# A graph attention kernel: TensorE turns the exponentials behind a step's projections instead of ahead of them

## Chip, cores and metric

One core of a Trainium2 chip runs the whole kernel. The metric is the device time of one execution in microseconds (us), given as the median of several runs. The trace and its rows come from one profiled execution.

## What is computed

Two layers (DEPTH = 2) of a graph attention network with two heads run over 3125 nodes of width 128 and 100000 edges. The edges are sorted by their target node. One layer of the reference, cut to what matters:

```python
def _gatv2(x, src, dst, Wl, bl, Wr, br, att, gat_b):
    xl = (x @ Wl + bl).reshape(n, HEADS, DIM)
    xr = (x @ Wr + br).reshape(n, HEADS, DIM)
    e = jax.nn.leaky_relu(xl[src] + xr[dst], NEG_SLOPE)
    score = jnp.einsum('ehd,hd->eh', e, att)
    smax = jax.ops.segment_max(score, dst, num_segments=n)
    ex = jnp.exp(score - smax[dst])
    denom = jax.ops.segment_sum(ex, dst, num_segments=n)
    alpha = ex / (denom[dst] + 1e-16)
    return jax.ops.segment_sum(xl[src] * alpha[..., None], dst, num_segments=n)
...
for i in range(DEPTH):
    h = _layer_norm(x, ln1_g[i], ln1_b[i])
    g = _gatv2(h, src, dst, ...)
    x = x + (g @ proj_W[i] + proj_b[i])
    h = _layer_norm(x, ln2_g[i], ln2_b[i])
    x = x + (jax.nn.gelu(h @ W1[i] + b1[i]) @ W2[i] + b2[i])
```

## The kernel before

**Units and steps.** The edges of a layer are cut into 391 units (NU) of 256 edges. Units go in steps of two (M = 2), so a layer has 196 steps (NO), numbered 0 to 195, and the last step holds the single unit 390. A function `edge_pass` holds the program of each engine for one layer and runs once per layer. The engines meet only through semaphores, and each engine executes its own list in order.

**What an edge step does on each engine.** GpSimd (POOL) fetches the table rows of the source nodes, `rows`, with two indirect transfers per unit (L969), so four in a step. A ring of 20 units (ROWS) holds them. The transfer for unit u waits until the sums of the step that used the place ten steps before are done. SyncE (SP) loads the other operands (`xrw`, `relb`). VectorE (DVE) makes the one-hot matrices `oh` of the next step (L1351), finds the running extreme of the scores (`low`, `nm`, `peak`, L1364 to L1382) and adds the sums into `acc` (L1454). ScalarE (ACT) applies the relu to `psum` and writes `lz` (L1209), takes the exponential `ex` (L1222), copies the turned weights to `wgt` (L1215), copies the scores to `hold_s` (L1230) and fills `lin` (L1237).

**TensorE's order.** TensorE runs five kinds of work in a step i of its main loop, for i from 0 to 194:

- `turn(i - 4)`, L1143: it transposes the exponentials `ex` of four steps before. It waits for `ex_ready`, which ScalarE signals in its own step i - 1.
- `late_work(i)`, L1168, L1172 and L1176: transposes and the second matmul of the node network, in only some of the steps.
- `project(u)` for both units of step i, L1091 and L1094: it waits for the unit's rows, its `xrw` and its one-hots, and writes the psum that the relu reads.
- `score(i - 1)`, L1066, L1071 and L1077, and then `total(i - 5)`, L1160, which multiplies `wgt` with `rows`.
- `node_work(i)`, L1109 to L1135: the node work on tiles of 128 nodes whose edges are all done. There are 25 tiles (NT), one after each eight steps.

From step 195 on a second loop runs with an order of its own (project, score, turn, total, late_work, node_work) for 24 more steps. There the last sums and the node network of the last tiles are finished. It stands the same before and after. This stretch is called the tail of a layer below, and the stretch ahead of it the main loop.

**Node work on ScalarE.** For each tile ScalarE needs a square root (L1274) and later a gelu (L1290). Their tables are not the exponential's, so each of them puts an ACT_TABLE_LOAD ahead of itself and another ahead of the next exponential (L1222). They stand between ScalarE's weigh and its exponential in that step.

Of the kernel before, what the change touches and what calls it, by code (L numbers as in the profile page):

```python
# [463 lines left out]
def hold(eng, semaphore, value, gate=None):  # L464


    if isinstance(value, int) and value <= 0:
        return
    eng.wait_ge(semaphore, value)
    if gate is not None:  # L470
        eng.sem_inc(gate)
# [306 lines left out]
def of_step(w):  # L778


    return [u for u in range(w * M, w * M + M) if 0 <= u < NU]
# [13 lines left out]
def edge_pass(nc, sb, sem, ps, wts, s, layer):  # L795
# [155 lines left out]
    def place(u):  # L951

        return u % (4 * M)

    def ring(u):

        return u // M % (ROWS // M)

    with nc.Block() as block:
# [98 lines left out]
        def _(pe):  # L1058
            def score(g):

                out = scores(g)
                n = len(of_step(g)) * HW
                hold(pe, held, g - 1)
                pe.wait_ge(lin_ready, g + 1)
                for t in range(K):
                    pe.matmul(out[0:n, t * P:t * P + P], lin[:, g % 2, t, 0:n], s["ident"][:, :], is_transpose=True,  # L1066
                              start=(t == 0), stop=False, skip_group_check=True)
                for u in of_step(g):
                    for h in range(H):
                        o = u % M * HW + h * W  # L1070
                        pe.matmul(out[o:o + W, 0:UE], s["mask_w"][:, h * W:h * W + W], oh[:, u % (3 * M), :],  # L1071
                                  start=False, stop=False, skip_group_check=True)
                pe.wait_ge(lz_ready, min(g * M + M, NU))
                for u in of_step(g):
                    for h in range(H):
                        o = u % M * HW + h * W
                        m = pe.matmul(out[o:o + W, 0:UE], w["att_w"][:, h * W:h * W + W],  # L1077
                                      lz[:, u % (2 * M), h * UE:h * UE + UE], start=False, stop=True, skip_group_check=True)
                m.then_inc(score_ready, 1)

            def project(u):

                z = ps[u % M]
                pe.wait_ge(rows_in[u % ROWS], (u // ROWS + 1) * (16 * K))
                pe.wait_ge(xr_in[place(u)], (u // (4 * M) + 1) * 16)
                pe.wait_ge(oh_ready, u // M + 1)
                hold(pe, lz_ready, u - M + 1)
                for h in range(H):
                    for t in range(K):
                        o = h * UE + t * P  # L1090
                        pe.matmul(z[:, o:o + P], rows[:, ring(u), t, u % M, h, 0:D], s["ident"][:, :], is_transpose=True,  # L1091
                                  start=(h == 0 and t == 0), stop=False, skip_group_check=True)
                for h in range(H):
                    m = pe.matmul(z[:, h * UE:h * UE + UE], xrw[:, place(u), h * D:h * D + D], oh[0:3 * W, u % (3 * M), :],  # L1094
                                  start=False, stop=(h == H - 1), skip_group_check=True)
                m.then_inc(z_ready, 1)
# [41 lines left out]
            def turn(g):  # L1138

                pe.wait_ge(ex_ready, g + 1)  # L1140
                hold(pe, wgt_ready, g)
                for t in range(K):
                    m = pe.transpose(ps[4][:, t * P:t * P + P], ex[:, g % 2, t * P:t * P + P], s["ident"][:, :])  # L1143
                m.then_inc(ex_turned, 1)

            def total(g):

                pe.wait_ge(wgt_ready, g + 1)
                if g < TAIL:
                    hold(pe, added, g)  # L1150
                else:
                    pe.wait_ge(lz_ready, NU)
                    hold(pe, added, g - 1)
                for u in of_step(g):
                    c = u % M * (D + 1)
                    for t in range(K):
                        for h in range(H):
                            o = t * HW + h * W
                            q = u % M * HW + h * W
                            m = pe.matmul(sum_bank(g)[o:o + W, c:c + D + 1], wgt[:, g % 2, t, q:q + W],  # L1160
                                          rows[:, ring(u), t, u % M, h, 0:D + 1], start=True, stop=True)
                m.then_inc(sums_ready, 1)

            def late_work(i):

                for t in nodes(i, 5):
                    pe.wait_ge(xn2_ready, t + 1)
                    pe.transpose(bank(t)[:, 0:P], xn2[t % 2][:, :], s["ident"][:, :]).then_inc(xn2_turned, 1)  # L1168
                for t in nodes(i, 13):
                    if not last:  # L1170
                        pe.wait_ge(xn1_ready, t + 1)
                        pe.transpose(bank(t)[:, 0:P], xn1[t % 2][:, :], s["ident"][:, :]).then_inc(xn1_turned, 1)  # L1172
                for t in nodes(i, 8):
                    pe.wait_ge(gelu_ready, t + 1)
                    for c in range(MLP // P):
                        m = pe.matmul(bank(t)[:, 0:D], ge[t % 2][:, c, :], w["w2"][:, c, :], start=(c == 0),  # L1176
                                      stop=(c == MLP // P - 1))
                    m.then_inc(down_ready, 1)

            for i in range(NO - 1):  # L1180
                if of_step(i - 4):
                    turn(i - 4)
                late_work(i)
                for u in of_step(i):
                    project(u)
                if of_step(i - 1):
                    score(i - 1)
                if of_step(i - 5):
                    total(i - 5)
                node_work(i)  # L1190
# [432 lines left out]
```

## Time and profile before

| | |
|---|---|
| median of 3 runs | 2196.34 us (2195.72 to 2197.27) |
| the profiled execution's own time | 2195.76 us |
| its span | 2194.1 us |
| mean granted TensorE clock | 0.894 |
| busy: PE, ACT, DVE, POOL | 78%, 67%, 56%, 70% |

The span runs from the first to the last instruction of the core, and 1.7 us of the execution's own time lie outside it. Busy shares are averages over the whole span. A row of the timeline gives the start, the duration, the engine, the line of the kernel and the tiles, and in brackets how long the engine had been idle and what released it.

### The profile page before, as it was taken

To read this page: it belongs to the slowest core of one execution; us is meant where nothing else is said; L and a number is where in the kernel's file an instruction comes from. 1 tells how busy PE (TensorE), PEld (TensorE's weight loads), DVE (VectorE), ACT (ScalarE), POOL (GpSimd) and SP (SyncE) were. 2 spreads that over 40 slices of the span, in tenths; PEclk is the share of its full clock that TensorE was granted. 3 is DMA by queue.
4 is the path that set the end of the run, shared out by engine and by line. 5 is a ranking of instruction groups with operands and counts; after the bars stand their busy time and mean duration, and the time that the engine had idled before them with its cause. 6 is when DMAs were issued, how large, how long until landed. Compare 5 with 4: busy or idle time off the path is not lost. (4 is left out here: it accounts for less than half of the span.)

```text
span 2194.1 us, 67356 instructions
## 1 busy us (share of the span) xinstructions
PE 1706.7 (78%) x19783; PEld 1308.7 (60%) x19783; DVE 1233.8 (56%) x5168; ACT 1462.3 (67%) x3260; POOL 1541.2 (70%) x1664
## 2 busy tenths in 40 slices
PE   2677887888888888888846778888887888778885
PEld 1355666666666666666534556666666666666664
DVE  7545565556565565556553455554655555555554
ACT  4455777777777777677634567677777776677674
POOL 3777777777777777777407777777777777777760
PEclk6888998999999999999977988998999899999896
DMA  4655556666666666665316556556556565565540
GB/s 114 202 157 152 158 162 165 168 161 170 162 165 165 162 171 165 161 169 164 100 37 171 153 148 167 158 154 164 156 155 165 153 166 160 149 167 158 151 132 9
DMA packets 236751, 332.74 MB, mean 152 GB/s; under 512 B 51010, under 2 KB 160490, under 8 KB 236394
## 3 DMA queue, kind: packets, MB, share of 16 engines
q0 software_dynamic: 75072, 208.30, 36.8%
q1 hardware_dynamic: 161322, 120.16, 18.5%
q8 instruction: 165, 2.70, 0.5%
q14 instruction: 192, 1.57, 0.2%
HBM read 308.02 MB, written 20.25 MB: 150 GB/s over the span
## 5 line engine op out<-in xcount | busy, mean ns | idle before, releaser
L969 POOL DMA_INDIRECT rows<-table,src_t x1564 | 1490.3, 953 | 483.7 <-issue 468.3
L1209 ACT ACTIVATE lz<-psum 128x512 f32<-128x512 f32 x782 | 467.0, 597 | 550.0 <-PE psum L1094 530.0
L1091 PE MATMUL psum<-ident,rows 128*128 128x128 f32 x3128 | 536.3, 299 | 111.5 <-DMA rows<-table,src_t 111.0
L1454 DVE SCALAR_TENSOR_TENSOR acc<-acc,keep,psum 128x129 f32 x782 | 273.0, 349 | 602.1 <-PE psum L1160 348.2
L1091 PEld LDWEIGHTS psum<-ident,rows 128*128 128x128 f32 x3128 | 409.8, 155 | 148.4 <-DMA rows<-table,src_t 139.3
L1143 PE MATMUL psum<-ident,ex 128*128 128x128 f32 x784 | 175.7, 308 | 292.6 <-ACT ex L1222 289.6
L1094 PE MATMUL psum<-oh,xrw 96*128 96x256 bf16 x1564 | 332.9, 297 | 0.0
L1143 PEld LDWEIGHTS psum<-ident,ex 128*128 128x128 f32 x784 | 87.3, 147 | 379.2 <-ACT ex L1222 347.7
L1160 PE MATMUL psum<-rows,wgt 128*32 128x129 f32 x6256 | 255.7, 285 | 5.3 <-DVE acc L1454 4.7
L1077 PE MATMUL psum<-lz,att_w 128*32 128x256 f32 x3128 | 257.2, 407 | 0.0
L1364 DVE TENSOR_REDUCE low<-hold_s 128x1 f32<-128x256 f32 x392 | 161.9, 413 | 164.1 <-ACT hold_s L1230 162.6
L1160 PEld LDWEIGHTS psum<-rows,wgt 128*32 128x32 f32 x6256 | 186.2, 116 | 103.2 <-issue 35.7
L1222 ACT ACTIVATE ex<-hold_s,peak 128x256 f32<-128x256 f32 x392 | 201.9, 515 | 66.7 <-DVE peak L1382 63.2
L1351 DVE TENSOR_SCALAR oh<-relb,win_col,less 128x256 bf16<-128x256 int16 x782 | 234.9, 344 | 11.1 <-DMA relb<-cyc_d 10.9
L1094 PEld LDWEIGHTS psum<-oh,xrw 96*128 96x128 bf16 x1564 | 167.9, 107 | 15.9
L1066 PE MATMUL psum<-ident,lin 128*128 128x128 f32 (+1 forms) x784 | 164.6, 294 | 0.0
L1237 ACT COPY lin<-rows 128x256 f32<-128x256 f32 x392 | 161.9, 413 | 0.0
L1230 ACT COPY hold_s<-psum 128x256 f32<-128x256 f32 x392 | 142.6, 364 | 17.5 <-PE psum L1077 17.1
L1215 ACT COPY wgt<-psum 128x256 f32<-128x256 f32 x392 | 143.6, 366 | 0.9 <-PE psum L1143 0.9
L1109 PE MATMUL psum<-stg,sel 128*64 128x129 f32 x1200 | 117.9, 291 | 4.3 <-ACT stg L1306 4.3
L1071 PE MATMUL psum<-oh,mask_w 128*32 128x256 bf16 x1564 | 120.6, 298 | 0.0
L1222 ACT ACT_TABLE_LOAD x90 | 115.5, 1283 | 1.6
(245 smaller groups left out, 1970.3 us busy)
## 6 DMA issues: line engine op xcount, KB each, us to landing
xrw<-xr_split SPq DMA_DIRECT2D x782, 48.0 KB
relb<-rel_d SPq DMA_DIRECT2D x194, 192.0 KB
rows<-table,src_t POOLq DMA_INDIRECT x1564
relb<-cyc_d SPq DMA_DIRECT2D x194, 64.0 KB
xr_split<-split SPq DMA_DIRECT2D x50, 192.0 KB, 1.9
table<-row SPq DMA_DIRECT2D x50, 130.0 KB, 2.1
x_mid<-x SPq DMA_DIRECT2D x25, 64.0 KB
xo<-x_mid SPq DMA_DIRECT2D x25, 64.0 KB
```

Source lines behind the costliest of these rows:

```text
L969: pool.indirect_dma_start(rows[:, ring(u), t, u % M, :, :].rearrange("p h c -> p (h c)"), None, s["tables"][layer][0:NP, :], bass.Indirect ...
L1066: pe.matmul(out[0:n, t * P:t * P + P], lin[:, g % 2, t, 0:n], s["ident"][:, :], is_transpose=True, start=(t == 0), stop=False, skip_group_ ...
L1077: m = pe.matmul(out[o:o + W, 0:UE], w["att_w"][:, h * W:h * W + W], lz[:, u % (2 * M), h * UE:h * UE + UE], start=False, stop=True, skip_g ...
L1091: pe.matmul(z[:, o:o + P], rows[:, ring(u), t, u % M, h, 0:D], s["ident"][:, :], is_transpose=True, start=(h == 0 and t == 0), stop=False, ...
L1094: m = pe.matmul(z[:, h * UE:h * UE + UE], xrw[:, place(u), h * D:h * D + D], oh[0:3 * W, u % (3 * M), :], start=False, stop=(h == H - 1), ...
L1143: m = pe.transpose(ps[4][:, t * P:t * P + P], ex[:, g % 2, t * P:t * P + P], s["ident"][:, :])
L1160: m = pe.matmul(sum_bank(g)[o:o + W, c:c + D + 1], wgt[:, g % 2, t, q:q + W], rows[:, ring(u), t, u % M, h, 0:D + 1], start=True, stop=True)
L1209: act.activation(lz[:, u % (2 * M), :], ps[u % M][:, :], ACT.Relu).then_inc(lz_ready, 1)
L1222: act.activation(ex[0:n, g % 2, :], hold_s[0:n, c, :], ACT.Exp, bias=peak[0:n, c:c + 1], scale=-1.0).then_inc(ex_ready, 1)
L1237: act.copy(lin[:, g % 2, :, :].rearrange("p t (c w) -> p (t c) w", w=W), rows[:, ring(g * M), :, :, :, D + 1:RC].rearrange("p t u h c -> p ...
L1351: m = v.tensor_scalar(oh[:, u % (3 * M), :], relb[:, u % RING, :], s["win_col"][:, 0:1], s["less"][:, 0:1], ALU.is_equal, ALU.subtract)
L1454: m = v.scalar_tensor_tensor(a, a, s["keep"][:, u:u + 1], sum_bank(g)[:, c:c + D + 1], ALU.mult, ALU.add)
```

## The change

In TensorE's main loop, `project` of step i moves to the front. The turning of the exponentials and the late node work follow behind it, and stand ahead of `score`. The lists of the other four engines are the same in both kernels, and so is TensorE's second loop.

```diff
             for i in range(NO - 1):
+                for u in of_step(i):
+                    project(u)
                 if of_step(i - 4):
                     turn(i - 4)
                 late_work(i)
-                for u in of_step(i):
-                    project(u)
                 if of_step(i - 1):
                     score(i - 1)
                 if of_step(i - 5):
                     total(i - 5)
                 node_work(i)
```

TensorE's list in the last step of the main loop (i = 194) of the first layer, before, with the last node work of step 193 ahead of it. `ex` are the exponentials, `rows` the gathered rows, `ge_3` the gelu's output:

```order
1993 L1109 MATMUL psum<-stg_3,sel 64x129 x6
1994 L1143 MATMUL psum<-ident,ex 128x128 x2
1995 L1176 MATMUL psum<-w_0,ge_3 128x128 x4
1996 L1091 MATMUL psum<-ident,rows 128x128 x4
1997 L1094 MATMUL psum<-oh,xrw 128x256 x2
1998 L1091 MATMUL psum<-ident,rows 128x128 x4
1999 L1094 MATMUL psum<-oh,xrw 128x256 x2
2000 L1066 MATMUL psum<-ident,lin 128x128 x2
2001 L1071 MATMUL psum<-oh,mask_w 32x256 x4
2002 L1077 MATMUL psum<-lz,att_w 32x256 x4
2003 L1160 MATMUL psum<-rows,wgt 32x129 x8
2004 L1109 MATMUL psum<-stg_3,sel 64x129 x6
```

The same place on TensorE in the changed kernel:

```order
1993 L1109 MATMUL psum<-stg_3,sel 64x129 x6
1994 L1091 MATMUL psum<-ident,rows 128x128 x4
1995 L1094 MATMUL psum<-oh,xrw 128x256 x2
1996 L1091 MATMUL psum<-ident,rows 128x128 x4
1997 L1094 MATMUL psum<-oh,xrw 128x256 x2
1998 L1143 MATMUL psum<-ident,ex 128x128 x2
1999 L1176 MATMUL psum<-w_0,ge_3 128x128 x4
2000 L1066 MATMUL psum<-ident,lin 128x128 x2
2001 L1071 MATMUL psum<-oh,mask_w 32x256 x4
2002 L1077 MATMUL psum<-lz,att_w 32x256 x4
2003 L1160 MATMUL psum<-rows,wgt 32x129 x8
2004 L1109 MATMUL psum<-stg_3,sel 64x129 x6
```

The four rows of the two projections (L1091, L1094) have moved ahead of the two turns (L1143) and of the late work (L1176). From row 2000 on the lists agree. The same exchange stands in each of the 195 steps of the main loop of both layers.

## Rows read from the trace of the kernel before

**Rows 1.** The page: busy time, share and instructions of each engine.

```profile
PE 1706.7 (78%) x19783; PEld 1308.7 (60%) x19783; DVE 1233.8 (56%) x5168; ACT 1462.3 (67%) x3260; POOL 1541.2 (70%) x1664
```

**Rows 2.** Waits of POOL: us in total, times, longest us.

```profile
POOL rows L969 <- issue: 468.3, 1525, 4.0
...
POOL rows L969 <- PE psum L1160: 11.0, 36, 0.3
```

**Rows 3.** Timeline of POOL, first and last gathers of both layers, and two between.

```profile
92.68 1.18 POOL L969 DMA_INDIRECT rows<-table,src_t  x1 [3.97 <-issue]
...
1053.08 0.95 POOL L969 DMA_INDIRECT rows<-table,src_t  x1 [0.30 <-issue]
...
1075.94 0.94 POOL L969 DMA_INDIRECT rows<-table,src_t  x1 [0.30 <-issue]
...
1149.34 0.97 POOL L969 DMA_INDIRECT rows<-table,src_t  x1 [3.73 <-POOLq L129]
...
2122.92 0.95 POOL L969 DMA_INDIRECT rows<-table,src_t  x1 [0.30 <-issue]
...
2130.42 0.95 POOL L969 DMA_INDIRECT rows<-table,src_t  x1 [0.30 <-issue]
```

**Rows 4.** Waits of PE: us in total, times, longest us.

```profile
PE psum L1143 <- ACT ex L1222: 289.6, 171, 3.1
PE psum L1091 <- DMA rows<-table,src_t: 111.0, 70, 17.7
```

**Rows 5.** Timeline of PE at the end of layer 0's main loop.

```profile
1057.65 0.89 PE L1091 MATMUL psum<-ident,rows 128*128 128x128 f32 x4 [1.22 <-DMA rows<-table,src_t]
...
1079.92 0.44 PE L1143 MATMUL psum<-ident,ex 128*128 128x128 f32 x2 [2.82 <-ACT ex L1222]
...
1081.09 0.60 PE L1091 MATMUL psum<-ident,rows 128*128 128x128 f32 x4
...
1082.41 0.38 PE L1066 MATMUL psum<-ident,lin 128*128 128x128 f32 x2
...
1084.90 0.66 PE L1091 MATMUL psum<-ident,rows 128*128 128x128 f32 x4
```

**Rows 6.** Timeline of DVE: the last full one-hots of each layer.

```profile
1075.67 0.59 DVE L1351 TENSOR_SCALAR oh<-relb,win_col,less 128x256 bf16<-128x256 int16 x2
...
2127.92 0.59 DVE L1351 TENSOR_SCALAR oh<-relb,win_col,less 128x256 bf16<-128x256 int16 x2
```

**Rows 7.** Timeline of ACT around the last gelu of the main loop, both layers.

```profile
1074.08 1.26 ACT L1209 ACTIVATE lz<-psum 128x512 f32<-128x512 f32 x2 [1.16 <-PE psum L1094]
...
1079.36 0.51 ACT L1222 ACTIVATE ex<-hold_s,peak 128x256 f32<-128x256 f32 x1
...
1081.95 1.25 ACT L1209 ACTIVATE lz<-psum 128x512 f32<-128x512 f32 x2 [1.21 <-PE psum L1094]
...
2126.70 1.08 ACT L1209 ACTIVATE lz<-psum 128x512 f32<-128x512 f32 x2
...
2135.43 0.60 ACT L1209 ACTIVATE lz<-psum 128x512 f32<-128x512 f32 x1 [2.54 <-PE psum L1094]
```

**Rows 8.** Timeline of PE at the end of layer 1's main loop.

```profile
2126.12 0.66 PE L1091 MATMUL psum<-ident,rows 128*128 128x128 f32 x4
...
2132.37 0.44 PE L1143 MATMUL psum<-ident,ex 128*128 128x128 f32 x2 [2.97 <-ACT ex L1222]
...
2133.90 1.06 PE L1091 MATMUL psum<-ident,rows 128*128 128x128 f32 x4
...
2136.46 0.43 PE L1066 MATMUL psum<-ident,lin 128*128 128x128 f32 x2
...
2139.00 0.66 PE L1091 MATMUL psum<-ident,rows 128*128 128x128 f32 x4
```

**Rows 9.** Windows over both tails: us, busy us of each engine, granted clock.

```profile
1085.00:1143.00 58.00, 34.44 (x255) 23.33 (x255) 31.97 (x135) 26.40 (x63) 0.00 (x0) 0.80 0.10 33
...
2139.00:2194.00 55.00, 30.05 (x244) 22.61 (x243) 25.74 (x111) 22.14 (x51) 0.00 (x0) 0.69 0.03 9
```

## The prediction

> **What bounds the kernel now.** I read the page's busy shares first. TensorE leads with 78%, POOL has 70% [rows 1], and by these shares alone one would go after TensorE. The waits of both engines say otherwise, and I read them next. TensorE waits 289.6 us for the exponential at the turn, in 171 places, and 111.0 us for gathered rows in 70 places [rows 4]. An engine with 400 us of such idle time is not the one that sets the pace. POOL never waits for another engine for longer than the 0.3 us that it also takes between any two gathers: 468.3 us of its idle time before L969 are called issue, and the 36 gathers that are put down to TensorE's L1160 have a longest wait of 0.3 us [rows 2]. The longest ones, of 4.0 us, stand ahead of a layer's first gather [rows 3]. So I went to POOL's timeline. A gather takes 0.95 us and 0.30 us lie ahead of it, 1.25 us together. Layer 0's 782 gathers run from 92.68 to 1076.88 us and layer 1's from 1149.34 to 2131.37 us [rows 3]. That is 984.2 and 982.0 us, or 1.26 us for each gather. POOL is therefore full from the first to the last gather of a layer, and the two main loops are its 1966 us. TensorE's waits inside them are slack that it must spend somewhere.
>
> What is left of the span is 2194.1 - 1966.2 = 227.9 us. It is 92.7 us ahead of the first gather, 72.5 us between the layers (1076.88 to 1149.34), and 62.7 us from the last gather to the end (2131.37 to 2194.1) [rows 3]. The change does not touch the first. The other two are the tails, and they begin for TensorE with the projection of unit 390: at 1084.90 us in layer 0 [rows 5] and at 2139.00 us in layer 1 [rows 8]. POOL has nothing to do in them, and the other engines hand short pieces of work to each other. TensorE is busy for 34.44 of 58 us and 30.05 of 55 us there, VectorE for 31.97 and 25.74, ScalarE for 26.40 and 22.14 [rows 9]. I take each tail as a rigid chain that starts earlier when all three engines enter it earlier. So the question is how far behind POOL they are when the gathers run out.
>
> **The change, part by part.** No instruction is added or removed. In 390 steps the two turns and the late work stand behind the projections. POOL, SP, VectorE and ScalarE keep their lists, and no DMA is issued from TensorE.
>
> *In the main loop: nothing.* POOL covers the gain. A turn that comes after the projection no longer holds the projection up while ScalarE loads tables, but the next rows come no sooner. Most of the 289.6 us turn into waits for rows or for one-hots. If this cover were gone, up to 289.6 us could come back. The waits that the new order adds are behind a late row: turn, late work, score and total are then queued behind the projection. For POOL that matters only if a total comes too late for the ring. The gathers of unit 388 need the sums of ten steps before, a total that TensorE does five steps before its projection. Five steps of four gathers are 25 us, against a lag of TensorE that is under 10 us at its largest below. A total that is later by the 1.3 us of a projection does not reach that, so I cost it at 0.
>
> *How late rows land.* The last gather of unit 381 starts at 1053.08 and ends at 1054.03 us; TensorE waited for it and began at 1057.65 us [rows 3, 5], which is 3.6 us. The last of layer 1's unit 387 ends at 2123.87 us and its projection runs at 2126.12 us without a wait [rows 3, 8], so 2.25 us are enough at times. These are the two bounds. The Trainium skill, "DMA: Bandwidth & Descriptors", section "Anatomy of one DMA — SWDGE (gpsimd) path", puts a transfer from GpSimd at a fixed 2.0 us plus its bytes at 436 GB/s. For the 133 KB of one gather this makes an estimate of 2.3 us by that page; the 2.25 us of the trace agree with it and the 3.6 us do not. With it no row would be late in what follows, and layer 1 would give 0.4 us more than I take.
>
> *Layer 0, step 194.* TensorE is free at 1079.92 - 2.82 = 1077.10 us, and stands until the exponential of step 190 is done (1079.36 + 0.51) [rows 5, 7]. In the new order it can do the projections in this gap. Their one-hots are done by 1075.67 + 0.59 = 1076.26 us [rows 6]. Unit 388's rows have landed, and unit 389's gathers end 2.50 us before those of 390, at 1074.38 us, so they land at 1078.0 us. The projections end at 1078.0 + 0.66 = 1078.7 us, half of the 1082.41 - 1081.09 = 1.32 us that the two take [rows 5]. Turn and late work follow as before, up to 1081.09 us, and then comes score at once. The whole 1.32 us fall out of TensorE's path. ScalarE gains as much: its next relu waited 1.21 us for this projection [rows 7]. Unit 390's rows land at 1076.88 + 3.6 = 1080.5 us, before TensorE gets there at 1083.6 us.
>
> *Layer 0, before that.* ScalarE's gelu step began late by 1.16 us, its wait for the projections of step 193 [rows 7]. These had been pushed back by a turn two steps earlier. By the rows of unit 387 (gathers ended 7.5 us before 390's, 1069.4 + 3.6 = 1073.0 us) the second projection can end at 1073.7 us, and the second relu at 1074.3 us rather than 1075.34, a gain of 1.0 us. The turn now stands in front of this step's score, which takes a little back. Bounds 0 and 1.16; I take 0.9, near the upper one, because a row of a wait stands for it. Layer 0 together: 1.3 + 0.9 = 2.2 us, bounds 1.3 and 2.5.
>
> *Layer 1, step 194.* TensorE is free at 2132.37 - 2.97 = 2129.40 us [rows 8]. The one-hots are done by 2127.92 + 0.59 = 2128.51 us [rows 6]. Here ScalarE did not wait for step 193's projections (its relu at 2126.70 us has no idle time ahead of it [rows 7]), so nothing comes from before. The two projections took 2136.46 - 2133.90 = 2.56 us [rows 8], against 1.32 in layer 0: these are the two levels of TensorE's clock, 1.2 and 2.4 GHz. The clock had fallen after the 2.97 us of idle time, while after layer 0's 2.82 us it had not. Three things set the gain. If the low stretch moves on to the work behind the turn, that work is longer by 2.56 - 1.32 = 1.24 us and only the 1.32 us of a fast projection are gained. If it goes away, the whole 2.56 us are, and the turn with the late work shrinks from 1.53 us (2133.90 - 2132.37) to layer 0's 1.17, 2.9 us together. And unit 389's gathers end at 2128.87 us: landing 3.6 us later its projection ends at 2133.2 us and holds the turn up by 0.8 us, landing 2.25 us later it holds up nothing. So the bounds are 1.32 - 0.8 = 0.5 and 2.9 us. I take 1.5: near the gain with a low clock, because in this layer the low clock did follow a wait of this length, with half of the 0.8 us taken off and a third of the way up to 2.9 added.
>
> *Sum.* 2.2 + 1.5 = 3.7 us, bounds 1.3 + 0.5 = 1.8 and 2.5 + 2.9 = 5.4. The profiled execution had 2195.76 us, so 2192.1 us for one like it. The median of the runs is 0.6 us above that execution, so I forecast 2192.6 us (2192.64), 0.17% under the median of before.
>
> **The rivals.**
>
> *The clock stays high.* The idle time in front of the turn is cut by the projection, so TensorE may keep its high clock at both ends. Layer 1 then gives 2.9 us, the sum is 2.2 + 2.9 = 5.1 us, and further low stretches in the tails (their granted clock is 0.80 and 0.69 [rows 9]) may go as well. Time 2191.2 us or less. For it speaks layer 0's end, where the clock held; against it layer 1's, and that the idle time is only moved, since rows arrive no sooner. The Trainium skill, "TensorE: Matmul & The Clock Gate", section "What's actually happening", says that the gate is set by how busy TensorE has been lately. By that rule splitting an idle stretch helps, and the time would be this rival's; the trace agrees at one of the two places.
>
> *The one-hots or VectorE take the place of the exponential.* In ordinary steps VectorE makes the one-hots right behind the `peak` that the exponential needs, so projection and turn are released at nearly the same time and little is gained. If VectorE's chain also sets when the tails begin, only one of the two projection times counts: a gain of 1.3 us or less, 2195.0 us. Against it: in both steps 194 the one-hots are ready before TensorE is free [rows 6].
>
> *The waits do come back.* If POOL were not the bound, the time would drop by tens of us, at most 289.6. [rows 2, 3] speak against it.
>
> *Slower: a low clock in the tails.* The tails start at another phase of the clock. If layer 0's tail had a granted clock of 0.70 in place of 0.80, its 34.44 us of TensorE work would grow by 34.44 x (0.80 / 0.70 - 1) = 4.9 us, all of it on the path at worst. With the gain of 3.7 this gives 2196.3 + 1.2 = 2197.5 us, and it decides from a clock of about 0.72 on (34.44 x (0.80 / 0.72 - 1) = 3.8 us). To be slower by more than 0.2% both tails would have to fall that far. The runs of before lie within 1.6 us of each other, so I don't think that the tails vary so much.
>
> **How the numbers follow.** A measurement of this kernel can tell about 0.2%, 4.4 us, from no change. Chances: the forecast, a gain of 1.8 to 5.0 us, 0.60, of which 0.13 lie beyond 4.4 us; the clock stays high 0.17; VectorE takes it 0.17; the waits come back 0.02; the slower rival 0.04, of which 0.02 beyond 0.2%. Faster by over 0.2%: 0.13 + 0.17 + 0.02 = 0.32. Slower: 0.02. Within 0.2%: 0.66. The range goes from 2189.0 us (the clock stays high and gives 7 us) to 2196.0 us (no more than 0.3 us gained), which leaves about 0.1 out.
>
> **What would show it.** In the changed kernel's waits, POOL's gathers should still wait at most 0.3 us for anything, with 1.25 us from one to the next; the distance from the first to the last gather of a layer stays at 984 and 982 us. TensorE's waits for the exponential at L1143 should fall below 80 us and those for rows at L1091 rise above 200 us. The time from a layer's last gather to TensorE's projection of unit 390 should shrink from 8.0 to about 5.8 us in layer 0 and from 7.6 to about 6.1 us in layer 1, and from there to the end of each tail (64.4 us to layer 1's first gather, 55.1 us to the end) it should stay the same within 1 us. I'm wrong if the distance between gathers changes, if the tails' lengths move by more than the entry does, or if TensorE's entry gains and ScalarE's or VectorE's does not.

## The result

The changed kernel takes 2185.76 us (median of 5 runs, 2184.97 to 2186.49), against 2195.79 us for the kernel before (median of 5 runs, 2195.71 to 2197.27). The ratio is 0.9953 with a 95% interval of 0.994 to 0.9966, so it is faster by about 10 us. I had forecast 2192.6 us and a range of 2189.0 to 2196.0 us: the time lies below the range, and the gain of 10.0 us is 2.7 times the 3.7 us that I had summed. Its profiled execution has a span of 2184.1 us and a mean granted clock of 0.916 (0.894 before).

The busy shares of the page, to be read beside [rows 1]:

```profile
PE 1690.0 (77%) x19783; PEld 1251.9 (57%) x19783; DVE 1237.0 (57%) x5168; ACT 1456.6 (67%) x3260; POOL 1537.9 (70%) x1664
```

TensorE's waits in the changed kernel (us in total, times, longest us), beside [rows 4]:

```profile
PE psum L1091 <- DMA rows<-table,src_t: 324.4, 250, 17.7
PE psum L1091 <- DVE oh L1351: 43.5, 69, 1.3
PE psum L1143 <- ACT ex L1222: 40.9, 49, 1.1
```

The waits for the exponential fell from 289.6 to 40.9 us, the waits for rows rose from 111.0 to 324.4, and waits for one-hots came up. The sum of the three hardly moved: 400.6 us for the first two before, 408.8 us for all three now. That is what it looks like when an engine off the path is freed: it waits for something else.

POOL's waits, beside [rows 2], and its first and last gathers, beside [rows 3]:

```profile
POOL rows L969 <- issue: 464.6, 1513, 4.0
...
POOL rows L969 <- PE psum L1160: 13.1, 43, 0.3
```

```profile
92.28 1.18 POOL L969 DMA_INDIRECT rows<-table,src_t  x1 [3.95 <-issue]
...
1073.63 0.95 POOL L969 DMA_INDIRECT rows<-table,src_t  x1 [0.30 <-issue]
...
1144.25 0.97 POOL L969 DMA_INDIRECT rows<-table,src_t  x1 [3.74 <-POOLq L129]
...
2123.88 0.95 POOL L969 DMA_INDIRECT rows<-table,src_t  x1 [0.30 <-issue]
```

POOL still never waits for TensorE longer than 0.3 us, but a layer's gathers are a little shorter: 982.3 us from 92.28 to 1074.58, and 980.6 us from 1144.25 to 2124.83. The ends of both main loops on TensorE, beside [rows 5, 8]:

```profile
1076.81 0.44 PE L1143 MATMUL psum<-ident,ex 128*128 128x128 f32 x2 [1.14 <-ACT ex L1222]
1077.08 1.06 PE L1176 MATMUL psum<-w,ge 128*128 128x128 f32 x8
1077.98 0.38 PE L1066 MATMUL psum<-ident,lin 128*128 128x128 f32 x2
...
1080.47 0.66 PE L1091 MATMUL psum<-ident,rows 128*128 128x128 f32 x4
```

```profile
2124.18 0.66 PE L1091 MATMUL psum<-ident,rows 128*128 128x128 f32 x4 [0.67 <-DMA rows<-table,src_t]
2124.68 0.38 PE L1094 MATMUL psum<-oh,xrw 96*128 96x256 bf16 x2
2125.32 0.44 PE L1143 MATMUL psum<-ident,ex 128*128 128x128 f32 x2 [0.26 <-ACT ex L1222]
2125.59 1.06 PE L1176 MATMUL psum<-w,ge 128*128 128x128 f32 x8
2126.48 0.38 PE L1066 MATMUL psum<-ident,lin 128*128 128x128 f32 x2
...
2128.97 0.66 PE L1091 MATMUL psum<-ident,rows 128*128 128x128 f32 x4
```

With these starts the span of any of the kernels can be cut into seven pieces, and they show where its time is. "Gathers" goes from a layer's first gather to the end of its last, "entry" from there to TensorE's projection of unit 390, and "rest" from there to the next layer's first gather or to the end. All in us, from one profiled execution each:

| kernel | span | first gather | gathers 0 | entry 0 | rest 0 | gathers 1 | entry 1 | rest 1 |
|---|---|---|---|---|---|---|---|---|
| before | 2194.1 | 92.7 | 984.2 | 8.0 | 64.4 | 982.0 | 7.6 | 55.1 |
| changed | 2184.1 | 92.3 | 982.3 | 5.9 | 63.8 | 980.6 | 4.1 | 55.2 |
| changed, again | 2181.2 | 92.3 | 983.3 | 4.1 | 62.8 | 980.5 | 4.1 | 54.1 |
| turn only | 2178.4 | 92.4 | 981.6 | 4.2 | 61.8 | 980.0 | 3.8 | 54.6 |
| turn only, again | 2180.6 | 91.8 | 983.0 | 3.7 | 63.6 | 980.6 | 3.7 | 54.3 |
| late work only | 2193.9 | 94.4 | 983.0 | 9.9 | 63.5 | 982.5 | 5.8 | 54.9 |
| last ten steps | 2183.4 | 92.2 | 983.5 | 4.4 | 63.7 | 980.3 | 4.2 | 55.1 |
| all but the last ten | 2192.5 | 93.1 | 982.1 | 9.7 | 64.4 | 981.2 | 8.0 | 54.0 |
| before, cut one-hots | 2185.3 | 93.0 | 979.8 | 8.4 | 64.5 | 978.2 | 7.5 | 54.0 |
| changed, cut one-hots | 2177.5 | 92.8 | 979.4 | 4.8 | 63.7 | 977.7 | 4.2 | 55.0 |

Between the first two rows lie 10.0 us: 2.1 and 3.5 in the two entries, 1.9 and 1.5 in the gathers, 0.7 and -0.1 in the rests, and 0.4 ahead of the first gather (the last digits add up with the unrounded values 984.20 - 982.30, 982.03 - 980.58, 8.02 - 5.89 and 7.63 - 4.14).

TensorE's clock has a part in the entries. This is how the two kernels look from 2 us before a layer's last gather ends to the projection of unit 390, first before, then changed, each for layer 0 and layer 1 (stretch, its us, busy us of TensorE, its weight loads, VectorE, ScalarE and POOL, then TensorE's granted clock, the share of the DMA engines and GB/s):

```profile
1074.88:1084.90 10.02, 7.20 (x105) 5.78 (x104) 4.45 (x21) 8.53 (x19) 1.70 (x2) 1.00 0.23 56
2129.37:2139.00 9.63, 6.66 (x65) 5.64 (x65) 2.68 (x12) 5.91 (x14) 1.69 (x2) 0.82 0.17 42
```

```profile
1072.58:1080.47 7.89, 6.75 (x96) 5.33 (x89) 4.12 (x18) 7.53 (x17) 1.70 (x2) 1.00 0.27 70
2122.83:2128.97 6.14, 5.22 (x64) 3.90 (x63) 2.31 (x11) 5.30 (x13) 1.70 (x2) 1.00 0.27 65
```

### The profile page after: what moved, and what is told of

Its sections match the earlier page's. It is cut to its first block and busy times, and to the rows that moved or that the text cites. A ratio compares the mean times of both kernels' runs of the same rounds, so it can differ in the third digit from the quotient of the medians.

```text
span 2184.1 us, 67356 instructions
## 1 busy us (share of the span) xinstructions
PE 1690.0 (77%) x19783; PEld 1251.9 (57%) x19783; DVE 1237.0 (57%) x5168; ACT 1456.6 (67%) x3260; POOL 1537.9 (70%) x1664
## 5 line engine op out<-in xcount | busy, mean ns | idle before, releaser
L1091 PE MATMUL psum<-ident,rows 128*128 128x128 f32 x3128 | 520.2, 291 | 371.9 <-DMA rows<-table,src_t 324.4
L1209 ACT ACTIVATE lz<-psum 128x512 f32<-128x512 f32 x782 | 457.9, 597 | 517.2 <-PE psum L1094 503.7
L1091 PEld LDWEIGHTS psum<-ident,rows 128*128 128x128 f32 x3128 | 354.9, 146 | 520.2 <-DMA rows<-table,src_t 426.4
L1454 DVE SCALAR_TENSOR_TENSOR acc<-acc,keep,psum 128x129 f32 x782 | 272.9, 349 | 566.5 <-PE psum L1160 324.2
L1094 PE MATMUL psum<-oh,xrw 96*128 96x256 bf16 x1564 | 314.1, 283 | 0.0
L1364 DVE TENSOR_REDUCE low<-hold_s 128x1 f32<-128x256 f32 x392 | 161.7, 412 | 150.8 <-ACT hold_s L1230 148.7
L1143 PE MATMUL psum<-ident,ex 128*128 128x128 f32 x784 | 166.4, 296 | 42.6 <-ACT ex L1222 40.9
L1094 PEld LDWEIGHTS psum<-oh,xrw 96*128 96x128 bf16 x1564 | 159.6, 102 | 11.7
L1143 PEld LDWEIGHTS psum<-ident,ex 128*128 128x128 f32 x784 | 103.7, 151 | 68.7 <-ACT ex L1222 59.5
```

The source lines that it names most:

```text
L1209: act.activation(lz[:, u % (2 * M), :], ps[u % M][:, :], ACT.Relu).then_inc(lz_ready, 1)
L1364: v.tensor_reduce(low[0:n * HW, 0:1], hold_s[0:n * HW, b % 4, :], AX, ALU.min).then_inc(low_ready, 1)
L1454: m = v.scalar_tensor_tensor(a, a, s["keep"][:, u:u + 1], sum_bank(g)[:, c:c + D + 1], ALU.mult, ALU.add)
```

## The experiments

Theory A, which I formed after the result: some 6 us come from how the layers end, where TensorE, ScalarE and VectorE stand nearer to the last gather, and some 3 us from gathers that run shorter because VectorE's one-hots fall elsewhere between them. Theory B: the ends need the new order all along, or the late work shares the gain. Theory C: the gathers' difference is the chance of a single execution. Theories D and E come up with their runs.

**Turn only.** The diff is against the changed kernel.

```diff
             for i in range(NO - 1):
+                late_work(i)
                 for u in of_step(i):
                     project(u)
                 if of_step(i - 4):
                     turn(i - 4)
-                late_work(i)
```

> Only the turn moves behind the projections; the late node work stays ahead of them. Theory A (the waits for the exponential are what counted): nearly the whole gain of 10.0 us, since the late work of a gelu step needs the gelu and not the exponential and is ready before it. 2185 to 2188 us; waits for the exponential at L1143 near 41 us as in the changed kernel. Rival B (the late work ahead of the projection is part of what held it): 2 us or more less gained than that, 2188 to 2191 us.

Measured: 2183.78 us (ratio to before 0.9946, 0.9933 to 0.996). TensorE's waits in it:

```profile
PE psum L1091 <- DMA rows<-table,src_t: 266.2, 190, 17.9
PE psum L1168 <- DVE xn L1521: 68.1, 48, 1.8
PE psum L1176 <- ACT ge L1290: 35.7, 46, 0.8
```

The time lies below the 2185 to 2188 us that I expected. No wait for the exponential is left among the longest, where I had expected 41 us. My reason that the late work would be ready was wrong: ahead of the projections it waits 68.1 us for VectorE and 35.7 us for the gelu. POOL covers these as it covered the turn's, and the time is as good as the changed kernel's. All of the gain comes with the turn alone.

**Late work only.** Against the changed kernel, the turn goes back:

```diff
             for i in range(NO - 1):
+                if of_step(i - 4):
+                    turn(i - 4)
                 for u in of_step(i):
                     project(u)
-                if of_step(i - 4):
-                    turn(i - 4)
                 late_work(i)
```

> Only the late node work moves behind the projections; the turn stays ahead of them. Theory A: the projection still stands behind the turn's wait, so little is gained, at most the 0.9 us of a late work at each layer's end: 2193.5 to 2196 us, waits for the exponential near 290 us. Rival B: 2 us or more gained, 2190 to 2193.5 us.

Measured: 2196.48 us, ratio 0.9999 (0.999 to 1.0008). Waits for the exponential 294.2 us. Nothing is gained, as A has it, and the small gain that it allowed did not come.

**The new order in the last ten steps of each layer's main loop only, and in all steps but those.**

```diff
             for i in range(NO - 1):
-                for u in of_step(i):
-                    project(u)
+                if i >= NO - 11:
+                    for u in of_step(i):
+                        project(u)
                 if of_step(i - 4):
                     turn(i - 4)
                 late_work(i)
+                if not (i >= NO - 11):
+                    for u in of_step(i):
+                        project(u)
```

The second kernel has `i < NO - 11` in both places.

> The new order stands in the last ten steps of the main loop of each layer alone. Theory A (6.6 of the 10.0 us come from how the layers end): the gathers of the layers take 984 and 982 us as before, the time from a layer's last gather to the projection of unit 390 falls from 8.0 and 7.6 to about 5.9 and 4.1 us, and the time is 2189 to 2191 us. Rival B (TensorE needs the new order all along to be near POOL at the end): those two stay above 7 us, 2193 us or more.

> The new order stands in all steps of the main loop but the last ten of each layer. Theory A (the other 3.4 us come from the gathers in the main loop, which are stretched less often when one-hots of VectorE fall elsewhere between them): the gathers of the layers take 982.3 and 980.6 us, the ends of the layers are as before, 2191.5 to 2193.5 us. Rival C (the gathers' difference between the two profiles is a chance of the single execution): 984 and 982 us again and 2195 to 2196.5 us.

Measured: 2187.86 us for the last ten steps (ratio 0.9962, 0.9949 to 0.9976) and 2193.39 us for all but those (0.9987, 0.9978 to 0.9996). Twenty of 390 steps bring 8.9 of the gain, against the median of before on that chip, 2196.72 us. TensorE waits 276.6 us for the exponential in that kernel, nearly as before, and these waits cost little: the time is 2 to 5 us above those of the changed kernel and of turn only. The other 370 steps take most of the wait away (58.4 us are left) and bring 3.3 us. Their entries are 9.7 and 8.0 us, not shorter than before. This shows the first half of A, with more in it than the 6.6 us I gave it (2187.86 us lies below the 2189 to 2191 us expected), and B falls. The second kernel came in at 2191.5 to 2193.5 us, as expected. Its profiled span is 1.6 us shorter than before: the gathers are 2.9 us shorter in sum and the entries 2.0 us longer. The end of layer 1 in the kernel with the last ten steps is close to the changed kernel's, 4.2 and 4.1 us. Its gathers of layer 1, at 980.3 us, are as short as the changed kernel's, though 185 of its 195 steps have the old order: that speaks for C, where the 982.1 and 981.2 us of the other kernel speak for A.

**One-hots cut to two columns, in both orders.** Both leave part of the computation out, as their expectations say.

```diff
+                    n = UE if u < 3 * M else 2
-                    m = v.tensor_scalar(oh[:, u % (3 * M), :], relb[:, u % RING, :], s["win_col"][:, 0:1],
+                    m = v.tensor_scalar(oh[:, u % (3 * M), 0:n], relb[:, u % RING, 0:n], s["win_col"][:, 0:1],
```

> The order of before; from the seventh unit on VectorE writes only the first 2 of the 256 columns of each one-hot, so stale columns are used and the output is not the reference's. Theory A (a gather is stretched when a one-hot begins just ahead of it): gathers over 0.975 us fall from 117 to under 20, and the gathers of the layers take about 978 and 977.5 us, 10 us less together. Rival C (the stretches have another source, such as DMA traffic): still some 100 of them, 984 and 982 us.

> The changed order with the same cut one-hots as in the run before it, with the same part of the output wrong. Theory A: gathers over 0.975 us under 20 here too, the layers' gathers take as long as in that run within 0.5 us, and what the change is worth then comes from the layers' ends alone: 5.5 to 9 us less than that run. Rival C: the layers' gathers differ by 3 us as between before and after, or more.

Measured: 2188.32 us for the order of before (ratio 0.9965) and 2178.04 us for the changed one (0.992). The difference of 10.3 us is a little more than the 5.5 to 9 us expected. I counted gathers of over 0.975 us and the time that they have beyond 0.9485 us, in each kernel's timeline of POOL:

```
kernel                    over 0.975 us   excess us   gathers of both layers us
before                        117           10.9            1966.2
late work only                106           10.2            1965.5
last ten steps                 87            8.4            1963.9
all but the last ten           89            7.9            1963.3
changed                        89            7.5            1962.9
changed, again                 87            8.2            1963.8
turn only                      65            6.2            1961.6
turn only, again               82            8.1            1963.6
before, cut one-hots           26            3.0            1957.9
changed, cut one-hots          20            2.3            1957.1
```

With the short one-hots most of the stretched gathers are gone, in both orders alike (26 and 20, where I had expected under 20), and the layers' gathers differ by 0.8 us in sum rather than by 3.4. The two kernels are 10.3 us apart by their medians and 7.8 by their profiles, of which 3.6 and 3.3 lie in the entries. So the one-hots are what stretches most of the gathers, and the ends alone make a difference of that size. That they were the source I had from the timelines before the run. Here is such a pair in the kernel before, VectorE's one-hots and POOL's gathers in order of time:

```profile
597.30 0.95 POOL L969 DMA_INDIRECT rows<-table,src_t  x1 [0.30 <-issue]
598.18 0.59 DVE L1351 TENSOR_SCALAR oh<-relb,win_col,less 128x256 bf16<-128x256 int16 x2
598.55 1.04 POOL L969 DMA_INDIRECT rows<-table,src_t  x1 [0.30 <-issue]
...
604.90 0.95 POOL L969 DMA_INDIRECT rows<-table,src_t  x1 [0.31 <-issue]
605.27 0.63 DVE L1351 TENSOR_SCALAR oh<-relb,win_col,less 128x256 bf16<-128x256 int16 x2
606.15 0.94 POOL L969 DMA_INDIRECT rows<-table,src_t  x1 [0.30 <-PE psum L1160]
```

A pair of one-hots that is under way when a gather starts can lengthen it (1.04 us). A pair that starts 0.4 us after the gather ahead of it has ended before the next one begins, and does not lengthen it (0.94 us). Over all pairs with a gather behind them:

```
pair of one-hots, as the next gather starts   pairs   this gather over 0.975 us
before:                  under way              193            91
before:                  already done           195            20
changed:                 under way              166            72
changed:                 already done           222             6
before, cut one-hots:    under way              152             8
```

The same timelines show how. In 81 of the 91 places of the kernel before, the gather took longer than its usual 0.946 us by the time that one of the one-hots still had to run when the gather started, less 0.12 to 0.13 us. In the pair shown, 598.77 - 598.55 = 0.22 us were left, and the gather took 0.09 us longer. It goes the other way too: 85 of the 782 one-hots of before took over 0.36 us, up to 0.54, where the usual one takes 0.33. 83 of these 85 began 0.48 to 0.64 us after a gather's start, where only 89 one-hots began at all. Of the other 26 stretched gathers 25 began while VectorE did node work between L1497 and L1584. None was stretched of the 199 gathers that began during its sums (L1454) and the 123 that began during its reduction (L1364). So whether a gather or a one-hot is lengthened is a matter of a few tenths of a us in where VectorE's work falls between the gathers.

The Trainium skill, "SBUF — State Buffer", section "Who interferes with whom", says that VectorE in a two-port mode, which tensor_scalar can enter, and GpSimd share a pair of ports, and that the one that issues first holds them for its whole instruction. The traces agree in this, that a gather that begins behind a one-hot is held until about the one-hot's end, and that a one-hot that begins at a certain place in a gather is held as well. No run shows which mode the one-hots run in.

**Half of the gathers left out, in both orders.**

```diff
-                for t in range(K):
+                for t in range(K if u < ROWS else 1):
...
-                pe.wait_ge(rows_in[u % ROWS], (u // ROWS + 1) * (16 * K))
+                pe.wait_ge(rows_in[u % ROWS], (u // ROWS + 2) * 16)
```

ScalarE's wait for the rows and POOL's last ones change in the same way.

> The order of before; from the 21st unit on only the first of a unit's two gathers is made and the second half of its rows is stale, so the output is not the reference's. POOL then has 2.5 us of gathers per step and is no longer what sets the pace. Theory A: the time falls until TensorE, ScalarE and VectorE bound it, 1950 to 2080 us.

> The changed order with the same half of the gathers left out. Theory A (POOL is the cover that hides the main loop's gain): without it the order is worth much more than 10 us, 60 to 200 us less than the run before it, since TensorE waits 290 us for the exponential in the old order. Rival D (projections are released by VectorE's one-hots as late as the turn by the exponential, and VectorE sets the pace then): less than 25 us between the two.

Measured: 2124.13 us in the order of before and 1928.22 us in the changed order (medians of 2 runs each). The first lies above the 1950 to 2080 us that I expected, so the order of before had less to gain from POOL than I thought; the difference between the two lies within the 60 to 200 us of A. TensorE's and POOL's waits without the second gathers, in the order of before:

```profile
PE psum L1143 <- ACT ex L1222: 300.6, 186, 2.9
PE psum L1091 <- DMA rows<-table,src_t: 55.4, 20, 17.7
```

```profile
POOL rows L969 <- PE psum L1160: 938.7, 353, 8.5
```

The same in the changed order:

```profile
PE psum L1091 <- DVE oh L1351: 143.1, 201, 1.5
PE psum L1091 <- DMA rows<-table,src_t: 60.2, 22, 18.8
PE psum L1143 <- ACT ex L1222: 57.7, 44, 1.6
```

```profile
POOL rows L969 <- PE psum L1160: 751.5, 354, 4.6
```

With POOL's work halved the same exchange of two calls is worth 195.9 us rather than 10. POOL now waits for TensorE in 353 places, for 8.5 us at the longest, so TensorE and those it waits for set the pace, and 242.9 us of waits for the exponential go. D has a part of its own in this: 143.1 us come back as waits for the one-hots. But it falls as the whole story, since under 25 us were to be left. Nor is the 195.9 us all waiting. TensorE's busy time is 1679.1 us in the first kernel and 1577.3 us in the second, for the same instructions, at a mean granted clock of 0.900 and 0.967; its idle time is 441.4 and 350.2 us. Of the 193.0 us between the two spans, 101.8 are shorter TensorE instructions and 91.2 less idle time. So the part in which the same instructions run faster is as large as that of the waits. That the shorter waits are what keeps the clock up is read from the two traces and not tested by itself. That the order of before without half its gathers is only 72 us faster than with all of them also shows how near TensorE was to POOL.

**One-hots by another instruction.** Both with the full one-hots and the same result:

```diff
-                    m = v.tensor_scalar(oh[:, u % (3 * M), :], relb[:, u % RING, :], s["win_col"][:, 0:1],
-                                        s["less"][:, 0:1], ALU.is_equal, ALU.subtract)
+                    m = v.scalar_tensor_tensor(oh[:, u % (3 * M), :], relb[:, u % RING, :], s["win_col"][:, 0:1],
+                                               s["less"][:, 0:1].to_broadcast([P, UE]), ALU.is_equal, ALU.subtract)
```

> The order of before; VectorE makes the full one-hots with another instruction of two tensor inputs (the second is the column less, repeated). The result is the reference's. Theory A, if what stretches a gather is the fast form of the one-column instruction: gathers over 0.975 us fall from 117 to under 40 and 2187 to 2191 us, 5 us or more less than before, unless the new instruction is slower by over 0.1 us. Rival E (any one-hot at that place stretches a gather): over 90 stretched gathers, 2195 to 2198 us.

> Only the turn behind the projections, as in the turn-only run, and the one-hots made with the other instruction. Theory A: both gains together, 2176 to 2181 us, the fastest kernel of the study with the reference's result. Rival E: 2183 to 2186 us, as the turn-only run.

Measured: 2224.4 us on the order of before (ratio 1.013, 1.0113 to 1.0148) and 2213.34 us on turn only (1.0079, 1.0065 to 1.0093). Both expectations were missed, on the wrong side. The group of the one-hots in the turn-only kernel, with the old and then the new instruction (busy us, mean ns of one, idle before):

```profile
L1351 DVE TENSOR_SCALAR oh<-relb,win_col,less 128x256 bf16<-128x256 int16 x782 | 236.1, 346 | 11.1 <-DMA relb<-cyc_d 10.9
```

```profile
L1351 DVE SCALAR_TENSOR_TENSOR oh<-relb,win_col,less 128x256 bf16<-128x256 int16 x782 | 338.7, 471 | 10.3 <-DMA relb<-cyc_d 10.1
```

It takes 0.471 us rather than 0.346. The gathers over 0.975 us rise from 117 to 192 in the order of before, and their excess from 10.9 to 35.6 us; 162 of the 192 began while a one-hot was under way; the layers' gathers take 997.5 and 993.6 us. So the new instruction stretches gathers too, and for longer. This makes 24.9 of the 27.9 us between the two spans; another 4.0 lie in layer 0's entry (12.0 us), and 0.9 come back elsewhere. The new one-hots themselves are never lengthened: all 782 take 0.47 to 0.49 us. E had it right that either kind of one-hot at that place is in the way; it missed that a longer one costs more. The place to look next is when they run, and not by which instruction; I did not try that.

**The changed kernel and turn only again, on one chip.**

> The changed kernel once more, for the spread of the gathers' time from one execution to another and beside the turn-only kernel on one chip. Theory A: 981.5 to 983 and 980 to 981.5 us for the layers' gathers, 2185 to 2187 us. Rival C (their difference is chance): anywhere from 980 to 984.5 us.

> The turn-only kernel once more, beside the changed kernel on one chip. If moving the late work costs something, as the first run suggests with 2 us, it is again 1 to 3 us faster than the changed kernel, 2182.5 to 2185 us. If that was the chip's or the execution's difference: within 0.7 us of it.

Measured: 2183.2 us (2182.85 to 2184.73) and 2185.93 us (2182.28 to 2188.18). In the first runs turn only had been 2 us faster, here it is 2.7 us slower, so no difference between them is shown, and no version with the reference's result beats the changed kernel beyond that scatter. The expectation for the changed kernel, 2185 to 2187 us, was missed by 1.8 us on the fast side. The changed kernel's ratio to before is 0.9944 here (0.993 to 0.9957). Its gathers take 983.3 and 980.5 us in this execution. In layer 0 that lies above the 983.0 us of the kernel with only the late work moved, so C holds in part: the two executions of the changed kernel differ by 1.0 us in layer 0's gathers, and the two of turn only by 1.4.

## Why the prediction was wrong

Point by point, by its own steps:

- **POOL bounds the main loops, and the waits for the exponential there are covered.** Right, and shown from both sides: 370 steps of the new order bring 3.3 us with the cover, and the exchange is worth 195.9 us without it, about half of it in TensorE's instructions, which are shorter at the higher granted clock. The rival that the waits come back needed POOL out of the way, as the text said.
- **"In the main loop: nothing."** This is the first step that failed. I counted POOL's gathers as a fixed grid of 1.25 us. 117 of them took over 0.975 us, 91 of these because a one-hot of VectorE was under way when they began, and how many there are is not fixed. By the prediction's own sign of being wrong, the distance between gathers changed. In the profiles this term is 3.4 us where I had 0. The cut one-hots show that the stretches are the source of it. How much of the 3.4 us belongs to the order is not settled: the two executions with no step in the new order have 10.9 and 10.2 us of excess, the four with the new order or the turn alone 6.2 to 8.2 us and the one with 185 new steps in 195 7.9 us, but the one with 185 old steps has 8.4 us.
- **Layer 0's end, 2.2 us.** Right in this profile, 2.1 us, and by its parts, but with luck. The turn started 3.04 us after the last gather's end (1079.92 - 1076.88) and now 2.23 us (1076.81 - 1074.58), 0.8 us where I had taken 0.9. The 1.32 us of the projections fell out whole. In the other executions with the new order at the end and the one-hots of before the entry was 3.7 to 4.4 us rather than 5.9, a gain of 3.6 to 4.4 us on the 8.0 of before and above my upper bound of 2.5. Those with the old order there took 8.0 to 12.0 us. Why the entry varies so much stays open.
- **Layer 1's end, 1.5 us.** This is the second step that failed, and it is the term that was mis-sized: 3.5 us. Each of its three choices went the same way. The clock stayed high (1.00 in the stretch shown above, 0.82 before), and the 2.56 us of the projections fell out whole where I had kept near 1.32; the late work shrank with it by 0.37 us (1.26 to 0.89). The rows were not late: unit 389's last gather ended at 2124.83 - 2.50 = 2122.33 us and its projection, which waited for them, began at 2124.18, so they landed in 1.85 us, under my lower bound of 2.25. My two rows were no bounds: over all of the changed kernel's waits for rows the same distance goes from 1.8 to 5.2 us. And the turn came 0.5 us earlier (2125.32 - 2124.83 = 0.49 us after the last gather's end, 1.00 before), from ScalarE, where I had taken nothing. 2.56 + 0.37 + 0.51 is the 3.5 us, with 0.05 for the rest. So the step that failed is the choice of a gain near that with a low clock.
- **The tails are rigid.** Right: 0.7 us less and 0.1 us more in the changed kernel's profile, though 61.8 to 64.5 us for layer 0 and 54.0 to 55.2 us for layer 1 over the profiles of the table.
- **The rivals.** What happened at layer 1's end is the one in which the clock stays high, to which I gave 0.17; it gave a sum of 5.1 us. In all seven profiled executions with the new order at the end and all gathers, the granted clock is 1.00 in both layers from 2 us before the last gather's end to unit 390's projection. In the five with the old order there, and its one wait of 2.8 to 3.0 us in each of these stretches, it is 0.82 to 0.88 in seven of ten stretches and 1.00 in three. Layer 0 of before was one of the three, and layer 1 of the kernel with only the late work moved another: its entry took 5.8 us, where the four other entries of layer 1 in the old order took 7.3 to 8.0. The kernel of the last ten steps shows 7.1 us in the entries alone (8.0 to 4.4 and 7.6 to 4.2), so even 5.4 us, my upper bound for the ends, was too low. The rival in which the one-hots take the place of the exponential holds only without the cover (143.1 us), and the time of the slower one did not come. Its condition did: over the first 58 us of layer 0's tail the granted clock is 0.72 in the changed kernel (the row stands below), the value from which I had let it decide, against 0.80 before. TensorE's busy time there is 34.66 us against 34.44 [rows 9], 0.2 us more and not 3.8. To scale the busy time by a stretch's mean granted clock was no estimate of its cost.

Layer 0's tail in the changed kernel, beside [rows 9]:

```profile
1080.57:1138.57 58.00, 34.66 (x255) 22.42 (x255) 31.96 (x135) 26.37 (x63) 0.12 (x2) 0.72 0.10 33
```

The range failed since I closed it with what the ends may give, at a gain of 7 us. On the 3.7 us of the sum came 3.4 us from the gathers and 2.0 us that layer 1's term was short; the other 0.9 us of the gain lie in layer 0's tail and ahead of the first gather. It had no term for a change of POOL's own instruction times, though gathers such as the one of 1.04 us stood in the timeline of before, and I had read the mean of the 1564 gathers and not their spread.

## What to carry to other kernels

Where one engine is full from first to last, a better order on another engine is worth only what it brings at the two ends of that stretch, and the size of it is read from how far each engine stands behind the last item of the full one, in more than one execution. A wait that can be done after other ready work belongs behind it all the same: here it cost nothing, and it was worth 196 us with half of the gathers left out, half of that in less idle time and half in TensorE's own instructions at a higher granted clock. The full engine's own instructions deserve a look at their spread, and not at their mean: what lengthens single ones may be an engine that never waits for it.

## What I had not expected of the hardware

A gather of GpSimd that takes 0.95 us otherwise took longer (1.04 us in the pair shown) when a one-hot of VectorE of 0.33 us was under way at its start: in 91 of 193 such places in the kernel before, against 20 of 195 others. What it took more was what the one-hot had left to run, less some 0.12 us. The one-hot in its turn took up to 0.54 us when it began 0.48 to 0.64 us into a gather. With an instruction of two tensor inputs and 0.47 us in place of the one-column form, the excess of the gathers grew from 10.9 to 35.6 us, and the one-hots were no longer lengthened.

TensorE's granted clock stayed high at layer 1's end, where TensorE's idle time of 2.97 us had become pieces of 0.67 and 0.26. It did so in all fourteen ends of layers with the new order, and in three of ten with the old one. By the rule of the Trainium skill that I cited, "TensorE: Matmul & The Clock Gate", section "What's actually happening", this would be expected.
